# Four attention layers on eight cores: the order of turned tile and score on TensorE and VectorE in the dense layers

## The chip, the cores and the metric

The kernel runs on the 8 cores of one Trainium2 chip, each working alone on its share. The time is device microseconds of the slowest core for one execution of the whole kernel. Lower is better.

## What is computed

The input is x of shape (2, 32, 32, 768): two images of 1024 tokens. Four layers follow one another, each `x = x + attention(group_norm(x))` with 12 heads of 64 channels, cut here to what matters:

```
qkv  = gn(x) @ w_qkv + b;  q, k, v = split into heads
attn = softmax(q @ k.T * scale + rel_h + rel_w, axis=-1)
x    = x + (attn @ v) @ w_out + b_out
```

Layer 0 attends within a 7 x 7 window (two-dimensional, grouped keys). Layers 1, 2 and 3 are dense over all 1024 tokens; layers 1 and 3 add relative-position terms, layer 2 has none. All data are float32.

## The kernel before

Cores 0 to 3 take image 0, cores 4 to 7 image 1. Layers 0 to 2 are computed in full by each core of an image; in layer 3 a core computes only the 256 tokens that it owns. The kernel is written in raw engine programs: each engine (TensorE, ScalarE, VectorE, GpSimd = POOL, SyncE) has its own list of instructions in a hand-made order, and semaphores tie them together. An engine takes its list in order, so an instruction that waits holds back all behind it.

The class `Unit` holds one layer. Its `kind` is 0 for layer 0 (local), 1 for layers 1 and 2 (dense, all tokens), 2 for layer 3 (dense, own tokens). The attention of a layer is a loop over tiles of 128 queries of one head: 96 tiles in kinds 0 and 1 (12 heads of 8 tiles), 24 in kind 2. One loop step `s` works on several tiles at different stages:

- `score(s)` on TensorE (line 635) multiplies the queries of tile s by all keys into two PSUM banks. Numbers are split into a rounded high and a low part, so it takes 6 matmuls of 512 columns in layers 1 and 3, and 4 in layer 2, which stacks the low keys beside the high ones. It waits for `exp_done` of tile s-2 in kind 1 and of tile s-1 in kind 2 (`SCORES` tiles of PSUM).
- `reduce(s)` on VectorE (L1289) takes the negated row maximum; `exponential(s)` on ScalarE (L1002) writes the probabilities and the row sum; `invert(s)` on VectorE (L1294) takes the reciprocal; `scale(s)` on POOL (L1456) multiplies the probabilities by it.
- `turn(s-2)` on TensorE (L680; `TURN` is 2 in the dense kinds) transposes the scaled tile with 8 transposes into two PSUM banks, 4 in each. It waits for the scaling of that tile, and for each bank until the tile before has been read out of it: `read_turned` on ScalarE (L995) reads the first bank, `read_turned` on VectorE (L1304) the second.
- `values(s-6)` on TensorE (L723; s-4 in kind 2) multiplies the turned tiles by v, in groups of four tiles (two in kind 2), so in every fourth step of kind 1. `out_read` on ScalarE (L969) and `out_add` on VectorE (L1313) take the result in the step after.
- `fill(s)` weaves in the projections of the next pair of heads. In kind 1 a pair lasts 16 steps: in steps 0 to 5 and 8 to 13 of a period, 6 matmuls of v or of k (L443 to L445); in steps 6 and 7 the turning of v. Steps 14 and 15 have none, nor have steps 80 to 95 of a layer, when no pair is left. In kind 2 a pair lasts 4 steps with 18 matmuls each, and the last 4 steps have none. ScalarE and VectorE read these results (L882 and L887, L1210 and L1219) in their own `fill`, and ScalarE rounds a weight block (L847).

In each step the engines take these pieces in the following order. TensorE: fill, score, turn, values. ScalarE: out_read, fill, rounding of queries (L899), read_turned, exponential. VectorE, in the dense kinds: invert(s-1), out_add, fill, reduce(s), read_turned(s-2). POOL: scale(s-1), low parts of queries and weights. In a layer's last head, the pieces that prepare the output projection (L1012, L1320) are woven in too. The order within a step is written out by hand, in the loops at lines 756 and 1323.

What follows is the code that the diff touches.

Of the kernel before, what the change touches and what calls it, by code (L numbers as in the profile page):

```python
# [51 lines left out]
TURN = (6, 2, 2)  # L52
# [36 lines left out]
def key_tiles(kind, t):  # L89
    return range(max(t - 1, 0), min(t + 2, QT)) if kind == 0 else range(QT)  # L90


def key_place(kind, t, kt):

    return kt - t + 1 if kind == 0 else kt
# [123 lines left out]
def build(nc, xT_in, wq_in, wk_in, wv_in, wo_in, params_in, rel_in, rel_own_in,  # L219
          onehot_in, mask_in, ident_in, ind_in, indT_in, own_in, x_mid, out):  # L220
    with ExitStack() as ctx:
# [96 lines left out]
        def prob_of(kind, g, t):  # L318
            flat = probs[:].rearrange("p a b -> p (a b)")
            at = (g % PROBS[kind]) * PROB_COLS[kind]  # L320
            return flat[:, at:at + P * len(key_tiles(kind, t))]
# [12 lines left out]
        def bank_of(kind, g, b, cols):  # L334
            bank = g % 2 if kind == 0 else b
            return ptb[:, bank, cols.start - b * HALF:cols.stop - b * HALF]
# [68 lines left out]
        def _(pe):  # L405
# [31 lines left out]
            def unit(u):  # L437
                kind = u.kind
# [196 lines left out]
                def score(g):  # L635
                    p, t = divmod(g, HT[kind])
                    part, place = divmod(g, PARTS[kind])
                    kv = kv_at(kind, p)
                    if place == 0:
                        pe.wait_ge(S["s_low"], u.at("s_low", part + 1))  # L640
                    if g == 0 and RAISED["onehot_back"][u.layer]:
                        pe.wait_ge(S["onehot_back"], u.at("onehot_back", 3))
                    if t == 0:
                        pe.wait_ge(S["k_low"], u.at("k_low", 4 * (kv // 2) + 3 + kv % 2))
                    pe.wait_ge(S["exp_done"], u.at("exp_done", g + 1 - SCORES[kind]))
                    cols = slice(place * P, (place + 1) * P)
                    q_high, q_low = sa[:, part % 3, cols], sl[:, part % 3, cols]
                    bank = score_of(kind, g, t)
                    tiles = key_tiles(kind, t)
                    for at in range(0, P * len(tiles), HALF):  # L650
                        wide = min(HALF, P * len(tiles) - at)
                        keys = slice(tiles[0] * P + at, tiles[0] * P + at + wide)
                        psum = bank[:, at:at + wide]
                        if BARE[u.layer]:
                            pe.matmul(psum, q_high, ma[:, kv % 3, keys], start=True, stop=False)
                            mm = pe.matmul(psum, q_low, ma[:, kv % 3, keys], start=False, stop=True)
                            continue
                        pe.matmul(psum, q_high, ma[:, kv % 3, keys], start=True, stop=False)  # L658
                        pe.matmul(psum, q_low, ma[:, kv % 3, keys], start=False, stop=False)  # L659
                        mm = pe.matmul(psum, q_high, ml[:, kv % 3, keys], start=False, stop=True)  # L660
                    mm.then_inc(S["score_ps"], 1)

                def turn(g):
                    t = g % HT[kind]
                    prob = prob_of(kind, g, t)
                    pe.wait_ge(S["scaled"], u.at("scaled", g + 1))
                    if g == 0:

                        pe.wait_ge(S["v_done"], u.at("v_done", 2))
                    for b in range(BANKS[kind]):  # L670
                        if kind == 0:
                            name = ("read_act", "read_dve")[g % 2]
                            pe.wait_ge(S[name], u.at(name, g // 2))
                        else:
                            name = ("read_act", "read_dve")[b]
                            pe.wait_ge(S[name], u.at(name, g))
                        for i, kt in enumerate(key_tiles(kind, t)):
                            at = key_place(kind, t, kt) * P
                            if not kind or at // HALF == b:
                                mm = pe.transpose(bank_of(kind, g, b, slice(at, at + P)), prob[:, i * P:(i + 1) * P],  # L680
                                                  ident[:])
                        mm.then_inc(S["turned"], 1)
# [59 lines left out]
                def early_product(h):  # L742

                    if h == 0:
                        split_is_ready("o", 0)
                        if kind == 0:
                            pe.wait_ge(S["exp_done"], u.at("exp_done", u.tiles - 3))
                    else:
                        pe.wait_ge(S["exp_done"], u.at("exp_done", u.tiles))
                    for j in range(len(PAIR_STEP[kind])):  # L750
                        if h == 0:
                            pe.wait_ge(S["o_high"], u.at("o_high", j + 1))
                        product(0, h, j, (0, 2) if h == 0 else (0,))

                last_values = u.tiles + VALUE[kind] - OUT_TILES[kind]
                for s in range(u.last_steps()):
                    if kind < 2 and s in (u.tiles, last_values):
                        early_product(0 if s == u.tiles else 1)
                    fill(s)
                    if s < u.tiles:  # L760
                        score(s)
                    if 0 <= s - TURN[kind] < u.tiles:
                        turn(s - TURN[kind])
                    g = s - VALUE[kind]
                    if 0 <= g < u.tiles and g % OUT_TILES[kind] == 0:
                        values(g)
# [32 lines left out]
            for u in units:  # L799
                unit(u)  # L800
# [259 lines left out]
        def _(dve):  # L1060
# [129 lines left out]
            def unit(u):  # L1190
                kind = u.kind
# [13 lines left out]
                def k_read(n, h, e, bank):  # L1205
                    head = 2 * n + e
                    cols = slice(h * HALF, (h + 1) * HALF)
                    dve.wait_ge(S["k_high"], u.at("k_high", 4 * n + 2 * h + e + 1))
                    low_part = ma[D:P, head % 3, cols] if BARE[u.layer] else ml[0:D, head % 3, cols]
                    dve.scalar_tensor_tensor(low_part, bank[e * D:(e + 1) * D, :],  # L1210
                                             par[e * D:(e + 1) * D, u.layer % 2, 1, n:n + 1],
                                             ma[0:D, head % 3, cols].bitcast(F32), ALU.add, ALU.subtract) \
                        .then_inc(S["k_low"], 1)
# [59 lines left out]
                def fill(s):  # L1273
                    n, j = u.filling(s)
                    if n is None:
                        return
                    f = u.fill
                    for h in range(2):
                        if f.k[h][-1] == j:
                            for e in range(2):  # L1280
                                k_read(n, h, e, fill_bank(kind, "k", h))
                    for g in range(2):
                        if f.turns[g] == j:
                            v_read(n, g, fill_bank(kind, "turn", g))
# [12 lines left out]
                def read_turned(g):  # L1297
                    if kind == 0 and g % 2 == 0:
                        return
                    b = 0 if kind == 0 else 1  # L1300
                    cols = turned_cols(kind, g % HT[kind], b)
                    dve.wait_ge(S["turned"], u.at("turned", g * BANKS[kind] + b + 1))
                    dve.wait_ge(S["value_ps"], u.at("value_ps", (g - TURNED[kind]) // OUT_TILES[kind] + 1))
                    dve.tensor_copy(turned_of(kind, g, cols), bank_of(kind, g, b, cols)).then_inc(S["read_dve"], 1)  # L1304
# [18 lines left out]
                for s in range(u.last_steps() + 1):  # L1323
                    if kind < 2 and PAIR_STEP[kind].get(s - 1, 4) < 4:
                        pair_low(PAIR_STEP[kind][s - 1])
                    if kind == 0 and s < u.tiles:
                        reduce(s)
                    if 1 <= s <= u.tiles:
                        invert(s - 1)
                    if u.out_of(s - 1) is not None:  # L1330
                        out_add(u.out_of(s - 1))
                    fill(s)
                    if kind and s < u.tiles:
                        reduce(s)
                    if 0 <= s - TURN[kind] < u.tiles:
                        read_turned(s - TURN[kind])

                if kind == 2:
                    for c in range(CH):
# [240 lines left out]
```

## Time and profile before

| | us |
|---|---|
| median of 3 runs (lowest to highest) | 1618.78 (1602.87 to 1637.32) |
| the profiled execution | 1602.7 |
| its span on the slowest core | 1600.9 |
| TensorE busy | 1529.2 |
| VectorE busy | 881.8 |
| ScalarE busy | 818.5 |
| POOL busy | 552.6 |

The span is the time from the first to the last instruction of the slowest core; the spans of the eight cores lie between 1596.3 and 1600.9 us. Matmuls overlap, and their ends are modelled, so the time from one group's start to the next one's start says more than the duration of a row. In the rows further down, PE is TensorE, DVE is VectorE, ACT is ScalarE. The row maxima of layer 1's tiles start between 405 and 795 us, those of layer 2 between 929 and 1288 us, those of layer 3 between 1410 and 1570 us.

### The profile page before, as it was taken

What the parts mean: (1) busy time and instruction counts of PE and PEld (TensorE: products, weight loads), DVE (VectorE), ACT (ScalarE), POOL (GpSimd) and SP (SyncE); (2) the same over time, 40 slices, a digit from 0 to 9 for tenths busy, and PEclk for the clock granted to TensorE, in tenths of its full rate; (3) what the DMA queues carried; (4) which work ended last, traced back from release to release, by engine and by line L of the source; (5) the groups of instructions that cost most, each with busy time, mean ns of one, the idle gap of its engine ahead of it and who ended that gap; (6) DMA issues with size and microseconds to landing.
All of it is one profiled execution on the core that took longest, in us unless ns stands there. A gap on an engine that the chain in (4) does not pass through costs nothing. (4 is left out here: it accounts for less than half of the span.)

```text
span 1600.9 us, 22256 instructions; the slowest of 8 cores (1596.3 to 1600.9 us)
## 1 busy us (share of the span) xinstructions
PE 1529.2 (96%) x8380; PEld 1167.5 (73%) x8380; DVE 881.8 (55%) x1536; ACT 818.5 (51%) x1434; POOL 552.6 (35%) x500
## 2 busy tenths in 40 slices
PE   4999899999999999999999999999999999899997
PEld 4887677775777777777677876777776677778775
DVE  6346774624555565556646355666566756734442
ACT  2256772338565555556623456656566724544441
POOL 0365761120443343334312244344444321033220
PEclk9999999999999999999999999999999999999999
DMA  4510004320000000000042110000000022301002
GB/s 122 138 30 1 1 1 145 106 60 11 20 11 10 11 13 19 11 1 1 1 145 102 50 30 11 11 21 11 11 11 1 1 83 66 109 20 31 21 10 60
DMA packets 21065, 60.72 MB, mean 38 GB/s; under 512 B 3008, under 2 KB 4032, under 8 KB 20832
## 3 DMA queue, kind: packets, MB, share of 16 engines
q1 hardware_dynamic: 17808, 51.70, 10.9%
q10 hardware_dynamic: 3152, 7.61, 1.3%
q8 instruction: 68, 1.11, 0.3%
q14 instruction: 37, 0.30, 0.1%
HBM read 52.22 MB, written 7.08 MB: 37 GB/s over the span
## 5 line engine op out<-in xcount | busy, mean ns | idle before, releaser
L1456 POOL TENSOR_SCALAR probs<-probs,rinv 128x1024 f32<-128x1024 f32 (+2 forms) x312 | 297.9, 957 | 561.9 <-DVE rinv L1294 561.3
L1289 DVE TENSOR_REDUCE negmax<-scb 128x1 f32<-128x1024 f32 (+2 forms) x312 | 313.2, 1004 | 162.4 <-PE scb L660 134.8
L1002 ACT ACTIVATE probs<-scb,negmax 128x1024 f32<-128x1024 f32 (+2 forms) x312 | 294.1, 943 | 141.9 <-DVE negmax L1289 140.6
L680 PE MATMUL ptb<-ident,probs 128*128 128x128 f32 x1992 | 273.2, 274 | 22.7 <-DVE turned L1304 14.5
L680 PEld LDWEIGHTS ptb<-ident,probs 128*128 128x128 f32 x1992 | 232.1, 140 | 68.0 <-POOL probs L1456 21.3
L1414 POOL TENSOR_TENSOR wlow<-wraw,whigh 128x768 fp32r<-128x768 f32 x76 | 143.0, 1882 | 388.7 <-ACT whigh L847 388.7
L995 ACT ACTIVATE turned<-ptb 128x512 f32<-128x512 f32 (+2 forms) x264 | 150.7, 571 | 187.4 <-PE ptb L680 185.6
L723 PE MATMUL pvb<-turned,vop 128*64 128x256 f32 (+3 forms) x1386 | 225.5, 466 | 0.8 <-DVE turned L1304 0.8
L1304 DVE COPY turned<-ptb 128x512 f32<-128x512 f32 (+2 forms) x264 | 172.1, 652 | 5.5 <-PE ptb L680 4.8
L723 PEld LDWEIGHTS pvb<-turned,vop 128*64 128x64 f32 x1386 | 104.5, 136 | 89.2 <-issue 71.1
L443 PE MATMUL pjb<-xh,whigh 128*128 128x512 f32 x348 | 150.6, 433 | 2.4 <-ACT vt L887 1.4
L1294 DVE RECIPROCAL rinv<-rsum 128x1 f32<-128x1 f32 x312 | 50.3, 161 | 165.3 <-ACT probs L1002 164.5
L658 PE MATMUL scb<-ma,sa 128*128 128x512 f32 (+2 forms) x336 | 136.1, 405 | 4.9 <-ACT probs L1002 4.9
L847 ACT ACTIVATE whigh<-wraw 128x768 fp32r<-128x768 f32 x82 | 69.2, 844 | 136.5 <-PE scb L738 59.7
L445 PE MATMUL pjb<-xh,wlow 128*128 128x512 f32 x348 | 137.6, 395 | 0.0
L444 PE MATMUL pjb<-xl,whigh 128*128 128x512 f32 x348 | 136.9, 393 | 0.0
L660 PE MATMUL scb<-ml,sa 128*128 128x512 f32 (+2 forms) x336 | 126.0, 375 | 0.0
L659 PE MATMUL scb<-ma,sl 128*128 128x512 f32 (+2 forms) x336 | 125.1, 372 | 0.0
L1449 POOL TENSOR_TENSOR sl<-x,sa 128x512 fp32r<-128x512 f32 (+1 forms) x84 | 100.5, 1199 | 70.9 <-ACT sa L899 68.9
L443 PE MATMUL scb<-xh,whigh 128*128 128x512 f32 x288 | 116.2, 403 | 4.7 <-DVE xl L1117 3.5
L445 PE MATMUL scb<-xh,wlow 128*128 128x512 f32 x288 | 113.2, 393 | 0.0
L444 PE MATMUL scb<-xl,whigh 128*128 128x512 f32 x288 | 113.1, 393 | 0.0
(171 smaller groups left out, 2335.3 us busy)
## 6 DMA issues: line engine op xcount, KB each, us to landing
wraw<-wq_in SPq DMA_DIRECT2D x24, 384.0 KB, 3.9
wraw<-wo_in SPq DMA_DIRECT2D x24, 384.0 KB, 3.7
wraw<-wk_in SPq DMA_DIRECT2D x20, 384.0 KB, 3.1
wraw<-wv_in SPq DMA_DIRECT2D x20, 384.0 KB, 3.2
x_mid<-x ACTq DMA_DIRECT2D x12, 512.0 KB, 5.2
probs<-x_mid SPq DMA_DIRECT2D x12, 512.0 KB, 4.9
x<-xT_in SPq DMA_DIRECT2D x6, 512.0 KB, 10.5
x<-mask_in SPq DMA_DIRECT2D x6, 512.0 KB, 6.9
```

The lines of the kernel that those rows point to most:

```text
L443: pe.matmul(bank, w_high, xh[:, c, cols], start=(c == 0), stop=False)
L444: pe.matmul(bank, w_high, xl[:, c, cols], start=False, stop=False)
L445: return pe.matmul(bank, w_low, xh[:, c, cols], start=False, stop=(c == CH - 1))
L658: pe.matmul(psum, q_high, ma[:, kv % 3, keys], start=True, stop=False)
L680: mm = pe.transpose(bank_of(kind, g, b, slice(at, at + P)), prob[:, i * P:(i + 1) * P], ident[:])
L723: mm = pe.matmul(bank[side * D:(side + 1) * D, 0, run[0] * P:(run[-1] + 1) * P], vop[:, kv // 2 % 2, kt, kv % 2], src, start=not begun[sid ...
L995: act.activation(turned_of(kind, g, cols), bank_of(kind, g, 0, cols), ACT.Copy) \
L1002: act.activation(prob_of(kind, g, t), score_of(kind, g, t), ACT.Exp, bias=negmax[:, g % COLS:g % COLS + 1], accum_out=rsum[:, g % COLS:g % ...
L1289: dve.tensor_reduce(negmax[:, g % COLS:g % COLS + 1], score_of(kind, g, t), AX.X, ALU.max, negate=True).then_inc(S["max_done"], 1)
L1304: dve.tensor_copy(turned_of(kind, g, cols), bank_of(kind, g, b, cols)).then_inc(S["read_dve"], 1)
L1414: pool.tensor_tensor(wlow[:, slot], wraw[:, slot], whigh[:, slot].bitcast(F32), ALU.subtract) \
L1456: pool.tensor_scalar(prob, prob, rinv[:, g % COLS:g % COLS + 1], 1.0, ALU.mult, ALU.mult) \
```

## The change

In the dense kinds, TensorE takes `turn(s-2)` ahead of `score(s)` in each step, and VectorE takes `read_turned(s-2)` ahead of `reduce(s)`. For kind 0 the order on both engines stays as it was. No instruction, wait or buffer is added or left out.

```diff
@@ -757,10 +757,12 @@
                     if kind < 2 and s in (u.tiles, last_values):
                         early_product(0 if s == u.tiles else 1)
                     fill(s)
-                    if s < u.tiles:
+                    if kind == 0 and s < u.tiles:
                         score(s)
                     if 0 <= s - TURN[kind] < u.tiles:
                         turn(s - TURN[kind])
+                    if kind and s < u.tiles:
+                        score(s)
                     g = s - VALUE[kind]
                     if 0 <= g < u.tiles and g % OUT_TILES[kind] == 0:
                         values(g)
@@ -1330,10 +1332,10 @@
                     if u.out_of(s - 1) is not None:
                         out_add(u.out_of(s - 1))
                     fill(s)
+                    if 0 <= s - TURN[kind] < u.tiles:
+                        read_turned(s - TURN[kind])
                     if kind and s < u.tiles:
                         reduce(s)
-                    if 0 <= s - TURN[kind] < u.tiles:
-                        read_turned(s - TURN[kind])
```

## Rows read from the trace of the kernel before

A timeline row holds the start and the duration in us, the engine and line, the operation, its output and input tiles, and how many instructions the row stands for; in brackets, the idle time ahead of it and what ended that. A row by stretch holds the stretch and its length, then the busy us (and instructions) of PE, PEld, DVE, ACT and POOL, the granted clock as a share of full speed, the DMA share and GB/s.

**Rows 1.** Busy time by stretch: layer 1's filled heads, layer 2's last head.

```profile
405.00:677.00 272.00, 270.21 (x1522) 204.95 (x1521) 152.21 (x229) 152.97 (x253) 106.14 (x88) 1.00 0.05 14
...
1237.00:1290.00 53.00, 49.98 (x296) 33.31 (x295) 38.73 (x58) 36.31 (x61) 20.41 (x18) 1.00 0.00 1
```

**Rows 2.** Timeline of layer 1's fourth head, all engines; the fifth head's first maximum.

```profile
604.25 1.03 PE L680 MATMUL ptb<-ident,probs 128*128 128x128 f32 x8
604.45 1.22 DVE L1289 TENSOR_REDUCE negmax<-scb 128x1 f32<-128x1024 f32 x1 [0.27 <-PE scb L660]
...
605.04 0.48 PE L443 MATMUL pjb<-xh,whigh 128*128 128x512 f32 x1
...
606.50 0.39 PE L658 MATMUL scb<-ma,sa 128*128 128x512 f32 x1
...
607.01 0.16 DVE L1294 RECIPROCAL rinv<-rsum 128x1 f32<-128x1 f32 x1 [0.73 <-ACT probs L1002]
...
607.26 1.12 POOL L1456 TENSOR_SCALAR probs<-probs,rinv 128x1024 f32<-128x1024 f32 x1 [4.07 <-DVE rinv L1294]
...
607.87 1.04 PE L680 MATMUL ptb<-ident,probs 128*128 128x128 f32 x8
608.07 1.23 DVE L1289 TENSOR_REDUCE negmax<-scb 128x1 f32<-128x1024 f32 x1 [0.90 <-PE scb L660]
...
616.10 3.65 PE L723 MATMUL pvb<-turned,vop 128*64 128x512 f32 x16
...
619.68 0.50 PE L443 MATMUL pjb<-xh,whigh 128*128 128x512 f32 x1
...
677.16 1.22 DVE L1289 TENSOR_REDUCE negmax<-scb 128x1 f32<-128x1024 f32 x1 [0.90 <-PE scb L660]
```

**Rows 3.** Timeline of layer 2, last (bare) head, all engines.

```profile
...
1239.16 1.20 DVE L1289 TENSOR_REDUCE negmax<-scb 128x1 f32<-128x1024 f32 x1
...
1239.33 1.12 POOL L1456 TENSOR_SCALAR probs<-probs,rinv 128x1024 f32<-128x1024 f32 x1 [3.77 <-DVE rinv L1294]
...
1240.28 0.68 DVE L1304 COPY turned<-ptb 128x512 f32<-128x512 f32 x1
...
1240.51 1.16 PE L680 MATMUL ptb<-ident,probs 128*128 128x128 f32 x8 [0.21 <-POOL probs L1456]
...
1241.77 1.21 DVE L1289 TENSOR_REDUCE negmax<-scb 128x1 f32<-128x1024 f32 x1
...
1244.70 1.20 DVE L1289 TENSOR_REDUCE negmax<-scb 128x1 f32<-128x1024 f32 x1
...
1257.52 1.21 DVE L1289 TENSOR_REDUCE negmax<-scb 128x1 f32<-128x1024 f32 x1
```

**Rows 4.** Timeline of layer 1, steps 13 and 14; TensorE's waits in layer 2 (us, times, longest).

```profile
...
663.53 1.38 ACT L882 ACTIVATE ma<-pjb,par 64x512 fp32r<-64x512 f32 x2
...
665.80 0.60 ACT L995 ACTIVATE turned<-ptb 128x512 f32<-128x512 f32 x1
...
667.67 0.66 PE L680 MATMUL ptb<-ident,probs 128*128 128x128 f32 x4 [0.27 <-DVE turned L1304]
...
PE ptb L680 <- ACT turned L995: 3.5, 8, 0.5
PE ptb L680 <- DVE turned L1304: 2.5, 5, 0.5
```

**Rows 5.** Timeline of ScalarE, layer 1's first exponential.

```profile
406.51 1.28 ACT L1002 ACT_TABLE_LOAD   x1 [3.03 <-DVE negmax L1289]
```

**Rows 6.** Timeline of TensorE, layer 3's last four score steps.

```profile
1554.21 0.76 PE L658 MATMUL scb<-ma,sa 128*128 128x512 f32 x1 [3.05 <-ACT probs L1002]
...
1556.90 1.37 PE L680 MATMUL ptb<-ident,probs 128*128 128x128 f32 x8
...
1564.46 0.47 PE L658 MATMUL scb<-ma,sa 128*128 128x512 f32 x1 [1.83 <-ACT probs L1002]
...
1565.92 1.04 PE L680 MATMUL ptb<-ident,probs 128*128 128x128 f32 x8
```

## The prediction

> **What bounds the kernel now.** The page's busy table comes first: TensorE is busy nearly all of the span, so nothing gains unless its own work or its waits shrink. The mean mixes stages, so the second view is the busy time by stretch [rows 1]. Layer 1's steps with projection work woven in (405 to 677 us) hold 270.2 us of TensorE in 272, while the last head of layer 2, which has no such work, holds 50.0 in 53 with VectorE at 38.7. The reader is to see two regimes: "filled" heads, where TensorE has no slack, and "bare" heads at a layer's end, where something else sets the pace.
>
> The timeline of one filled step of layer 1 [rows 2] gives the prices, each from one start to the next. A tile's turn (8 transposes) takes 604.25 to 605.04 = 0.79; a fill (6 projection matmuls) 605.04 to 606.50 = 1.46; a score (6 matmuls) 606.50 to 607.87 = 1.37; a values group 616.10 to 619.68 = 3.58. Layer 2 has 4 matmuls in a score instead of 6, so I take 1.37 x 4/6 = 0.92. A head of 16 steps lasts 608.07 to 677.16 = 69.1, and its parts are 16 x (1.37 + 0.79) + 4 x 3.58 + 12 x 1.46 + 0.8 (two turns of v) = 67.2. TensorE loses 1.9 us a head today.
>
> The same rows give the latency that the change leans on. A score leaves TensorE at 604.25; the maximum starts 0.20 later, the reciprocal, behind the exponential, 2.56 after the maximum's start, the scaling 0.25 after that and lasts 1.12. With 0.06 from the scaling's end to the transposes (1240.45 to 1240.51 [rows 3]), a tile can be turned **4.0 us after its maximum starts**, 4.2 after its score ends.
>
> In the bare head [rows 3], the maxima stand 1239.16 to 1241.77 = 2.61 apart: maximum (1.12 to the next start), the read of a turned tile, VectorE's idle time of 0.73 until the exponential is over (as in [rows 2]), reciprocal, next maximum. The read of the turned tile lies inside the exponential and costs nothing. Four steps take 1244.70 to 1257.52 = 12.8, against 4 x (0.92 + 0.79) + 3.58 = 10.4 of TensorE work: this VectorE loop is the bound there.
>
> **The change part by part.** No instruction, byte or wait is added; two orders change in layers 1 to 3. Layer 0 has another kind and keeps its order.
>
> *TensorE: turn(s-2) ahead of score(s).* Before, two scores and two turns lay between the end of score(s-2) and turn(s-2), plus any fills and values. Now there are one turn and one score (2.16 in layer 1, 1.71 in layer 2), plus the values of s-2 or s-1 and the fills of s-1 and s. Against 4.2 that is enough with two fills (5.1 and 4.6) or with values (5.7 and more). It is too little in two of 16 steps of a filled head, and in bare steps. While the turn waits, score(s) stands behind it on TensorE, and behind that the values and the next fill; VectorE and ScalarE then wait for that score.
>
> At step 14 there is no fill, and the step before has the second half of the keys on ScalarE. With zero at the end of the fill of step 13, maximum(12) started at -1.26 (before: -2.05). ScalarE is in order: its exponential ends at 1.2, then two reads of keys and a weight rounding (663.53 to 665.80 = 2.27 [rows 4]), then the read of tile 11's first half, 0.6. Turn(12) needs that bank and starts at 4.15, where score(13) left TensorE at 2.16: a stall of 2.0. Before, the same spot showed a wait of 0.27, and lost some 0.5 with what the modelled ends hide. At step 6 the fill is only a turn of v (0.4): the exponential of step 4 ends at 1.2, a read of v (priced as half of the two reads of keys, 1.38) and a weight rounding take 1.6, the bank's read 0.6, so turn(4) starts at some 3.3 where TensorE was free at 2.56: 0.7. Net for layer 1: 2.0 + 0.7 - 0.5 = 2.2 a head. In layer 2 the scores are 0.45 shorter, and the stalls that much longer: 2.5 and 1.1, less the 1.2 a head that the turns wait for the two readers now (3.5 + 2.5 over five heads [rows 4]): 2.4. Five filled heads each: **11 + 12 us**. Bounds: -9 (last rival) to twice that (a like stall at step 10, where ScalarE reads keys too; a values group follows there and should cover it).
>
> *VectorE: the read of the turned tile ahead of the maximum.* In step s VectorE takes reciprocal(s-1), read(s-2), maximum(s). The read (0.61 net of overlap: 0.68, its neighbours overlap by 0.08) leaves the exponential's shadow and joins the loop: 2.61 + 0.61 = 3.22 us a step. In filled steps of layer 1 (3.62) TensorE still covers it; in those of layer 2 (0.79 + 1.46 + 0.92 = 3.17) it is 0.05 over, which the values steps give back. The bare head has no cover. With zero at the end of a values group in layer 1: maximum(3) starts at 2.36 behind its score. Turn(2) and score(4) end at 4.32, reciprocal(3) stands at 4.9, the read ends at 5.6: maximum(4) at 5.6. Turn(3) waits for 2.36 + 4.0 = 6.36, a stall of 2.0; maximum(5) is at 8.84. Turn(4) waits for 5.6 + 4.0 = 9.6, score and values follow: 9.6 + 0.79 + 1.37 + 3.58 = 15.3 for four steps. The same steps in layer 2 give 1.95, 5.19, 9.2 and 9.2 + 0.79 + 0.92 + 3.58 = 14.5. By the same arithmetic the order of before gives 12.55 and 12.4, and [rows 3] measured 12.8 in layer 2: the method reads 0.4 low. So +2.7 and +2.0 per four steps, four times each: **11 + 8 us**. Bounds: -13 (last rival) to 13 + 10, if the 0.4 by which the method reads low comes on top.
>
> *Small terms.* The first exponential of a layer loads its table, 1.28 [rows 5]; turn(0) then needs 4.2 + 1.28 = 5.5 after its score, with 4.3 (layer 1) and 3.9 (layer 2) of work between: 1.2 + 1.6. At each layer's end the last turn moves some 0.4 with its maximum: 0.9. Layer 3 has 18 projection matmuls in a step (three fills, 4.4), so all its waits are covered while they last; its last four steps wait for exponentials anyway (3.05 and 1.83 [rows 6]), and a turn now fills part of that: I take -1, bounds -2 to +2.
>
> Sum: 23 + 19 + 2.8 + 0.9 - 1 = 44.7, say **+44**. ScalarE's program and the DMA issue order don't change, and POOL's scaling only has less time to be done in.
>
> The profiled execution took 1602.7 us (span 1600.9 and 1.8 around it): 1602.7 + 44 = 1647. The three runs shown have a median of 1618.8, 16 above it, and I add half of that: **1655 us**.
>
> **What the idle gaps do to the clock.** In layer 3 TensorE waited 3.05 us, and the score after it took 1554.21 to 1556.90 = 2.69, near twice the 1.37 of other scores, so the clock stood at the lower of its two levels; after a wait of 1.83 the score took 1564.46 to 1565.92 = 1.46, at the upper one [rows 6]. My stalls of 2.0 to 2.5 lie between, nearer to 1.83, so I count none. [...]
>
> **Rivals.**
> - *Only the bare heads pay.* If the bank read on ScalarE comes earlier than I put it, the stalls of steps 6 and 14 are covered: 44 - 23 = +21, 1624 to 1632. For it: TensorE hardly waits there now. Against: ScalarE's queue is in order and its keys' reads lie just there [rows 4].
> - *The gaps drop the clock.* Ten gaps at step 14 and some eight in the bare heads, each with a score 2.69 - 1.37 = 1.3 dearer and a slow turn or values matmuls behind it, 1.65 in all: 18 x 1.65 = 30 more, 1685. For it the 3.05 gap, against it the 1.83 one.
> - *Faster: the earlier read frees the bank.* Today a bare values group waits for VectorE's read, which stands behind a maximum; ahead of it, the bank comes free 1.1 earlier. Were that what ends last, and not the loop of reciprocal, read, maximum and exponential, bare heads would fall to TensorE's own work (10.4 for 12.8, some 10 us in layer 2 and 3 in layer 1), and the 0.5 to 1.2 of step 14 would go (9): -22, 1581 to 1589. It decides where VectorE's 0.73 of idle time before the reciprocal is not in the way; [rows 2, 3] show that it is, in filled and bare steps.
>
> **How the numbers follow.** Forecast 0.68, bare heads only 0.20, clock 0.09, faster 0.03. Runs of this kernel differ enough that about 2%, 32 us, is what can be told from no change. Slower by over that: 0.68 + 0.09 = 0.77; within: 0.20; faster: 0.03. The range reaches down to the bare-heads case, 1625, and up past the clock case, 1690.
>
> **What would show it.** In the changed profile, maxima of a bare head should stand 3.2 apart instead of 2.6, and its four steps take 14.5 to 15.5; VectorE's idle time before the reciprocal grows from 0.73 to about 1.35. TensorE's turns should show waits of 2 us for ScalarE's read of the bank at step 14 of filled heads, and waits for POOL in bare ones. Filled heads of layer 1 should take 71 us instead of 69.1, layer 3 the same. I am wrong if filled heads keep 69.1, if bare maxima stay at 2.6, or if the granted clock falls in layers 1 and 2.

## The result, and the profile after

The changed kernel took 1660.02 us (median of 4 runs, 1647.60 to 1779.86), the kernel before 1610.87 beside it (median of 4, 1602.87 to 1637.32). The ratio is 1.0255, with a 95% interval of 1.016 to 1.0349: slower than before, while the interval leaves open whether by more than the 2% that can be told here. The profiled execution took 1649.28 us, with a span of 1647.5 on core 0; before it was 1602.7 and 1600.9. So the trace shows 46.6 us more, where the sum said 44. In some runs some of the cores show a lower granted clock and spans some per cent longer; the spans and rows quoted below are those of the other cores.

The time from a layer's first to its last row maximum says where they went: layer 1 390.2 before and 412.8 after, layer 2 359.2 and 383.8, layer 3 160.2 and 160.5 (core 5 before, core 0 after).

The first view is the timeline of core 0 in three places: layer 1's fourth head from its first maximum to the next head's, with the surroundings of step 14 (answers to [rows 2, 4]); four steps of layer 1's bare head; and the step with which layer 2's bare head begins (answers to [rows 3]).

```profile
615.13 1.23 DVE L1291 TENSOR_REDUCE negmax<-scb 128x1 f32<-128x1024 f32 x1 [0.29 <-PE scb L660]
...
672.69 0.84 ACT L849 ACTIVATE whigh<-wraw 128x768 fp32r<-128x768 f32 x1
673.56 0.69 DVE L1306 COPY turned<-ptb 128x512 f32<-128x512 f32 x1
673.56 0.60 ACT L997 ACTIVATE turned<-ptb 128x512 f32<-128x512 f32 x1
...
674.30 1.06 PE L680 MATMUL ptb<-ident,probs 128*128 128x128 f32 x8 [1.86 <-ACT turned L997]
...
686.41 1.23 DVE L1291 TENSOR_REDUCE negmax<-scb 128x1 f32<-128x1024 f32 x1 [0.28 <-PE scb L660]
...
769.98 1.23 DVE L1291 TENSOR_REDUCE negmax<-scb 128x1 f32<-128x1024 f32 x1 [0.38 <-PE scb L660]
...
785.72 1.23 DVE L1291 TENSOR_REDUCE negmax<-scb 128x1 f32<-128x1024 f32 x1 [0.37 <-PE scb L660]
...
1271.69 1.22 DVE L1291 TENSOR_REDUCE negmax<-scb 128x1 f32<-128x1024 f32 x1
...
1274.23 0.16 DVE L1296 RECIPROCAL rinv<-rsum 128x1 f32<-128x1 f32 x1 [1.33 <-ACT probs L1004]
1274.32 0.69 DVE L1306 COPY turned<-ptb 128x512 f32<-128x512 f32 x1
...
1274.92 1.21 DVE L1291 TENSOR_REDUCE negmax<-scb 128x1 f32<-128x1024 f32 x1
...
1275.67 1.09 PE L680 MATMUL ptb<-ident,probs 128*128 128x128 f32 x8 [2.24 <-POOL probs L1458]
```

A filled head now takes 615.13 to 686.41 = 71.3 us. At step 14 the transposes start after 1.86 us without work: ScalarE's copy of the first of the tile's two banks ended at 674.16, behind the weight rounding that started at 672.69. The same row before showed a wait of 0.27 [rows 4]. VectorE's copy of the second bank starts in the same moment, 673.56; that detail matters below. Four steps of layer 1's bare head take 769.98 to 785.72 = 15.7. The last five rows lie where layer 2's bare head begins, in steps without a fill: VectorE is idle for 1.33 us ahead of the reciprocal (0.73 in [rows 2]), because the read of the turned tile (1274.32) now stands between reciprocal and maximum instead of inside that gap, and the maxima are 1271.69 to 1274.92 = 3.23 apart, where [rows 3] had 2.61.

The second view is TensorE's waits by the line waited for (total us, times, longest), in layer 1's filled heads, its bare head, layer 2's filled heads and its bare head.

```profile
PE ptb L680 <- ACT turned L997: 11.5, 10, 1.9
...
PE ptb L680 <- POOL probs L1458: 7.6, 6, 1.8
PE ptb L680 <- ACT turned L997: 3.6, 3, 1.9
...
PE ptb L680 <- ACT turned L997: 15.1, 10, 2.4
...
PE ptb L680 <- POOL probs L1458: 8.8, 6, 2.2
PE ptb L680 <- ACT turned L997: 5.1, 4, 2.3
```

Filled heads wait twice each for ScalarE's copy, bare heads for GpSimd's scaling, as forecast. The bare heads also wait three and four times for ScalarE's copy, 3.6 and 5.1 us, which the forecast did not have. Before, the turns of layer 2 waited 3.5 and 2.5 us in all for the two readers [rows 4].

### The profile page after: what moved, and what is told of

It reads as the page before. It is cut to its first block and busy times, and to the rows that moved or that the text cites. A ratio compares the mean times of both kernels' runs of the same rounds, so it can differ in the third digit from the quotient of the medians.

```text
span 1647.5 us, 22256 instructions; the slowest of 8 cores (1639.2 to 1647.5 us)
## 1 busy us (share of the span) xinstructions
PE 1531.3 (93%) x8380; PEld 1162.4 (71%) x8380; DVE 885.0 (54%) x1536; ACT 807.2 (49%) x1434; POOL 553.3 (34%) x500
## 5 line engine op out<-in xcount | busy, mean ns | idle before, releaser
L1004 ACT ACTIVATE probs<-scb,negmax 128x1024 f32<-128x1024 f32 (+2 forms) x312 | 294.1, 943 | 394.4 <-DVE negmax L1291 390.2
L658 PE MATMUL scb<-ma,sa 128*128 128x512 f32 (+2 forms) x336 | 141.7, 422 | 3.7 <-ACT probs L1004 3.7
L443 PE MATMUL pjb<-xh,whigh 128*128 128x512 f32 x348 | 141.9, 408 | 1.1 <-ACT x L916 1.0
```

The source lines that it names most:

```text
L443: pe.matmul(bank, w_high, xh[:, c, cols], start=(c == 0), stop=False)
L1004: act.activation(prob_of(kind, g, t), score_of(kind, g, t), ACT.Exp, bias=negmax[:, g % COLS:g % COLS + 1], accum_out=rsum[:, g % COLS:g % ...
```

## The experiments

**One order at a time.** TensorE's edit alone (VectorE as before):

```diff
-                    if s < u.tiles:
+                    if kind == 0 and s < u.tiles:
                         score(s)
                     if 0 <= s - TURN[kind] < u.tiles:
                         turn(s - TURN[kind])
+                    if kind and s < u.tiles:
+                        score(s)
```

> Only TensorE's order is changed (turn ahead of score in the dense layers); VectorE keeps maximum, then read. My theory (the two edits hang together through the second bank): the maximum waits for a score, the read stands behind that maximum, and the next turn's second half waits for the read, so a step cannot be shorter than 0.2 + 1.12 + 0.61 + 0.06 + 0.39 + the score: 3.76 us in layer 1 (now 3.62) and 3.31 in layer 2 (3.17); four bare steps take 17.0 to 17.5 (layer 1) and 15.2 to 15.7 (layer 2). Sum: +60 to +80 us over the kernel before, so worse than both edits together (+47). Rival (the edits add up, TensorE's part being the stalls of the filled heads only): +25 to +28 us, filled steps as in the changed kernel, bare maxima back at 2.6.

Measured: 1702.0 us for the profiled run, span 1700.2, so 99 more than before and 53 more than the whole change. Layer 1's maxima stand 3.97 apart in plain steps of filled and of bare heads alike. The rows are VectorE's maxima in the timeline of this kernel, and then TensorE's waits in layer 1.

```profile
628.08 1.23 DVE L1291 TENSOR_REDUCE negmax<-scb 128x1 f32<-128x1024 f32 x1 [1.22 <-PE scb L660]
632.05 1.23 DVE L1291 TENSOR_REDUCE negmax<-scb 128x1 f32<-128x1024 f32 x1 [1.24 <-PE scb L660]
```

```profile
PE ptb L680 <- DVE turned L1306: 17.0, 19, 1.5
```

The maximum waits for a score that stands behind a turn, and the turn waits for a copy that stands behind the maximum before: the two orders belong together. The floor by that loop had been put at 3.76 and 3.31; it is 3.97 and 3.50, 0.2 more in both layers, and the time ran past the expected band by that and by drops of the clock in five heads, some 7 us on core 0.

VectorE's edit alone (TensorE as before):

```diff
                     fill(s)
+                    if 0 <= s - TURN[kind] < u.tiles:
+                        read_turned(s - TURN[kind])
                     if kind and s < u.tiles:
                         reduce(s)
-                    if 0 <= s - TURN[kind] < u.tiles:
-                        read_turned(s - TURN[kind])
```

> Only VectorE's order is changed (read of the turned tile ahead of the maximum); TensorE keeps score, then turn. My theory: the maximum now stands behind a turn that TensorE takes after the score, so it comes some 1.4 us later in filled steps, which TensorE's work still covers: heads of layer 1 about 70 us instead of 69.1, of layer 2 about 64 instead of 62.8. In bare heads the read joins VectorE's loop, 3.2 us a step, four steps 14.8 to 15.3 in layer 1 and 14.2 to 14.8 in layer 2, nearly as in the changed kernel. Sum: +25 to +32 us over before. Rival (the edits add up): +20 us, all of it in the bare heads. Rival (the read is not in the loop, the turns' waits alone cost time): no change.

Measured: 1635 to 1642 us of span on cores 0 to 3, some 40 more than before, above the band. Layers 1 and 2 gave their part (405.2 and 379.5 from first to last maximum). What was missed is layer 3, 167.2 instead of 160.2. The rows are its last maxima, and VectorE's copy ahead of the third.

```profile
1590.29 1.22 DVE L1289 TENSOR_REDUCE negmax<-scb 128x1 f32<-128x1024 f32 x1
1596.04 1.22 DVE L1289 TENSOR_REDUCE negmax<-scb 128x1 f32<-128x1024 f32 x1
...
1601.24 0.69 DVE L1304 COPY turned<-ptb 128x512 f32<-128x512 f32 x1 [2.49 <-PE ptb L680]
1601.85 1.22 DVE L1289 TENSOR_REDUCE negmax<-scb 128x1 f32<-128x1024 f32 x1
```

They stand 5.8 apart where the kernel before has 4.3: there a score waits for the exponential of the tile just before, and the maximum now stands behind the copy, which waits 2.49 us for a turn that TensorE takes behind that score.

**One kind of step at a time.** Both edits, only in filled steps (as here) or only in the bare head of layers 1 and 2 (`s >= 80`):

```diff
+                    turn_ahead = kind == 1 and s < 80
-                    if s < u.tiles:
+                    if not turn_ahead and s < u.tiles:
                         score(s)
                     if 0 <= s - TURN[kind] < u.tiles:
                         turn(s - TURN[kind])
+                    if turn_ahead and s < u.tiles:
+                        score(s)
```

VectorE's loop is split in the same manner.

> Both edits, but only in layers 1 and 2 and there only in steps 0 to 79 (the heads with projection work); the last 16 steps of these layers and layer 3 as before. My theory: +25 to +28 us over before, filled heads 71.3 and 65.1 as in the changed kernel, bare four steps at 12.8 to 13.1. Rival (only the bare heads pay): 0 to +5.

> Both edits, but only in the last 16 steps (80 to 95) of layers 1 and 2; all else as before. My theory: +18 to +22 us over before, bare four steps at 15.9 and 15.1, filled heads at 69.1 and 62.8. Rival (only the filled heads pay): 0 to +5. With e3 it should make up the whole change but for layer 3, where I expect nothing.

Measured: filled steps alone 1630.8 us for the profiled run (median of 4 runs 1642.06, ratio 1.0239, interval 1.0106 to 1.0373: slower, and again open whether by more than 2%), spans of 1621 to 1629 against 1596 to 1601 before, so 25 to 28 more; filled heads 71.3 and 65.0, bare heads 50.1 and 49.1 as before. Bare heads alone: 1616 to 1622 us of span on cores 0, 1 and 4 to 7, some 20 more; the bare heads take 60.1 and 56.8 to 59.1, the filled ones 69.1 and 62.8. Both came as expected, and the two parts add up to the whole (28 + 20 against 46.6 on the slowest cores). "Only the bare heads pay" is out: filled heads pay the larger part.

**What holds a filled head.** The prediction laid the stall of step 14 on ScalarE's late copy. First ScalarE alone copies ahead of its filling:

```diff
+                    if kind == 1 and 0 <= s - TURN[kind] < u.tiles:
+                        read_turned(s - TURN[kind])
                     fill(s)
...
-                    if 0 <= s - TURN[kind] < u.tiles:
+                    if kind != 1 and 0 <= s - TURN[kind] < u.tiles:
                         read_turned(s - TURN[kind])
```

> The changed kernel, and in layers 1 and 2 ScalarE reads its half of the turned tile ahead of that step's filling (key reads, weight rounding) instead of behind it. My theory of step 14 is that the turn waits for two readings of the bank, ScalarE's and VectorE's, and that VectorE's stands behind its own key read, which itself waits for ScalarE's key read: moving ScalarE's alone then leaves the second half of the turn waiting nearly as long. Expected: a filled head of layer 1 at 71.0 to 71.3 us (71.3 in the changed kernel), 0 to 4 us off the whole time, and turns that wait for VectorE's copy where they waited for ScalarE's. The rival, that ScalarE's late reading is the whole stall as the prediction told it: step 14 gives back 1.3 to 2 us a filled head, ten heads, 13 to 20 us.

Then VectorE too, with the same edit in its loop:

> The changed kernel, and in layers 1 and 2 both ScalarE and VectorE read their halves of the turned tile ahead of that step's filling. Theory (both readings hold the bank at step 14): the wait there falls from about 2.0 us to the 0.6 us that GpSimd's scaling leaves, a filled head of layer 1 goes from 71.3 to about 69.7 and of layer 2 from 65.1 to about 63.4, the bare heads stay where they are, and the whole comes down by 13 to 18 us. Rival (the scaling by GpSimd is what ends that wait, and the readings only end last in the records): no head gets shorter by more than 0.4 us, and the whole by less than 4 us.

The rows are TensorE's waits in layer 1's filled heads of the first of these kernels (core 4).

```profile
PE ptb L680 <- DVE turned L1308: 6.4, 5, 1.3
PE ptb L680 <- POOL probs L1460: 3.2, 6, 1.2
```

ScalarE alone: the waits for its copy are gone and five waits for VectorE's copy of the second half stand in their place, one a head. Heads without a drop of the clock take 71.0 instead of 71.3. The span came out near 1652 on cores 4 to 7, 56 more than before on the same cores, not 0 to 4 us less than the changed kernel: in three of five filled heads of layer 1 on core 4 the clock fell (72.2 and 72.6 in two of them, 69.3 for 68.0 in the first), which the expectation had not counted.

With both copies early a head of layer 1 takes 607.42 to 677.19 = 69.8 (rows of VectorE in this kernel, core 4), and layer 2's turns wait for the scaling alone (TensorE's waits in its filled heads).

```profile
607.42 1.23 DVE L1293 TENSOR_REDUCE negmax<-scb 128x1 f32<-128x1024 f32 x1
...
677.19 1.22 DVE L1293 TENSOR_REDUCE negmax<-scb 128x1 f32<-128x1024 f32 x1
```

```profile
PE ptb L680 <- POOL probs L1462: 10.3, 11, 1.7
PE pjb L529 <- ACT vt L889: 2.8, 5, 0.6
PE pjb L443 <- DVE vop L1223: 2.3, 5, 0.5
```

So layer 1 behaves as the theory says: the two banks, each held by its reader, cost 1.5 of the 2.2 us a head; of the other 0.7 a later run's shorter copy takes 0.3, and what the rest is stays open. Layer 2 doesn't: its heads stay at 65.0 to 65.1, though the 15.1 us of waits for ScalarE's copy are gone. Others have taken their place. The turns wait 10.3 us for the scaling, and the readings of v, which this edit puts behind the copies, hold TensorE for 2.8 and 2.3 more. That is 15.4 us in all, against 15.1 and 1.7 for the scaling in the changed kernel, so this run does not show a head of layer 2 without stalls. The span is 36 us above before's on cores 4 to 7, where the changed kernel is 47 above: 11 less, not 13 to 18. Some 7 of them are layer 1's; the rest is that no filled head of layer 2 shows a drop of the clock on core 4 any more, where the changed kernel had four.

**Layer 2's other limit.** VectorE's copy is cut to 128 of its 512 columns, first in the bare heads (as here), then also in each layer's filled heads from the second on (`g >= 16`):

```diff
                     dve.wait_ge(S["value_ps"], u.at("value_ps", (g - TURNED[kind]) // OUT_TILES[kind] + 1))
+                    if kind == 1 and g >= 80:
+                        cols = slice(cols.start, cols.start + (cols.stop - cols.start) // 4)
                     dve.tensor_copy(turned_of(kind, g, cols), bank_of(kind, g, b, cols)).then_inc(S["read_dve"], 1)
```

> The changed kernel, and in the bare head of layers 1 and 2 VectorE's copy of the turned tile takes the first 128 of its 512 columns (the other 384 stay what an older tile left, so the attention output of that head is not the reference's). As the prediction told it, the copy of 0.69 us is what lengthens VectorE's round from 2.61 to 3.24: with a copy of about 0.3 the maxima would stand 2.85 apart, some 4 to 5 us less a bare head, 8 to 11 us off the whole. The rival is a second round nearly as long, which the turn's place on TensorE makes by itself: reciprocal to turn 1.44 us, turn and score 1.96 us in layer 2 and 2.42 in layer 1, then the maximum and the exponential some 2.75, 6.15 and 6.6 us for two steps, 3.1 and 3.3 a step: then the maxima stand 3.1 apart in layer 2 and stay at 3.25 in layer 1, and the whole comes down by 0 to 4 us.

The rows are maxima of the two bare heads, layer 1 and then layer 2 (core 4).

```profile
769.60 1.22 DVE L1291 TENSOR_REDUCE negmax<-scb 128x1 f32<-128x1024 f32 x1
773.36 1.23 DVE L1291 TENSOR_REDUCE negmax<-scb 128x1 f32<-128x1024 f32 x1 [0.84 <-PE scb L660]
776.20 1.22 DVE L1291 TENSOR_REDUCE negmax<-scb 128x1 f32<-128x1024 f32 x1
...
1301.23 1.23 DVE L1291 TENSOR_REDUCE negmax<-scb 128x1 f32<-128x1024 f32 x1 [0.29 <-PE scb L656]
1304.07 1.22 DVE L1291 TENSOR_REDUCE negmax<-scb 128x1 f32<-128x1024 f32 x1
1307.27 1.23 DVE L1291 TENSOR_REDUCE negmax<-scb 128x1 f32<-128x1024 f32 x1 [0.28 <-PE scb L656]
```

The maxima no longer come at one pace: 2.84, then 3.76 in layer 1, a pair in 6.60; 2.84 and 3.20 in layer 2, a pair in 6.04. The rival's 6.6 and 6.15 were for just these pairs. Every other maximum now waits for its score, which stands behind a turn, and the turns of layer 1's bare head wait for the scaling (five times) or for ScalarE's copy (three times). The bare heads give back 1.3 us in layer 1 and the span some 1 to 2 us. So a second loop of nearly the same length, reciprocal, scaling, turn, score, maximum, exponential over two steps, lies right below VectorE's round; a shorter copy alone does not undo the loss.

> The changed kernel, and in layers 1 and 2, from each layer's second head on, VectorE's copy of the turned tile takes the first 128 of its 512 columns (the other 384 stay what an older tile left, so the attention output of those heads is not the reference's). It asks what lengthened the filled heads of layer 2 from 62.8 to 65.1 us. Theory: the copy in VectorE's round, in every step and with no help from the stalls of TensorE; a copy shorter by 0.4 us then takes 0.4 off each of some six steps in which that round is last, and a head of layer 2 comes to 62.5 to 63.5. Rival, the prediction's own account: the stalls at steps 6 and 14, for ScalarE's late reading of the bank, carry it; ScalarE's reading is not touched, so a head stays at 64.7 to 65.1. Both expect a filled head of layer 1, where the stall of step 14 is on the path, at 70.3 to 71.3 (71.3 in the changed kernel), and bare heads as in the run before, 58.8 and some 56.

The rows are three intervals of a layer 2 head (core 1) and TensorE's waits in layer 2's filled heads.

```profile
1123.85 1.23 DVE L1291 TENSOR_REDUCE negmax<-scb 128x1 f32<-128x1024 f32 x1 [0.25 <-PE scb L656]
1128.75 1.22 DVE L1291 TENSOR_REDUCE negmax<-scb 128x1 f32<-128x1024 f32 x1
1131.59 1.21 DVE L1291 TENSOR_REDUCE negmax<-scb 128x1 f32<-128x1024 f32 x1
1136.93 1.23 DVE L1291 TENSOR_REDUCE negmax<-scb 128x1 f32<-128x1024 f32 x1 [0.31 <-PE scb L656]
```

```profile
PE ptb L680 <- ACT turned L997: 14.8, 10, 2.4
```

The shorter copy takes 0.4 off each step in which VectorE's round is last (4.90 and 2.84 here, 5.29 and 3.23 in the changed kernel), and the step behind the stall takes it back (5.34 against 4.49): heads of layer 2 last 64.9, layer 1's 71.3. The theory that the copy alone carries layer 2 falls, the heads lie in the band of its rival, and the stalls are there with 14.8 us. (The whole time, 1653.7 to 1706.5 us, says nothing here: some cores took 150 us from layer 1's last to layer 2's first maximum and others 133, a stretch that the edit doesn't touch.)

So neither edit alone shortens a head of layer 2. The last run of this group has both, the early copies and the short one:

> The changed kernel with both edits of the two runs before it together: ScalarE and VectorE read the turned tile ahead of the filling in layers 1 and 2, and from each layer's second head on VectorE's copy takes 128 of its 512 columns (the other 384 stay what an older tile left, so the attention output of those heads is not the reference's). Taking away the stalls alone left a filled head of layer 2 at 65.0, shortening VectorE's round alone at 64.9. Theory: two limits of nearly equal length stand side by side there, the bank that is read late and VectorE's round, and either holds the head at 65; with both eased it comes to 62.8 to 63.8, and a filled head of layer 1 to 69.0 to 69.6. Rival: a third limit that neither run touched (the scaling by GpSimd between reciprocal and turn) holds the head at 64.6 or more.

Measured: 63.3 to 63.7 a head in layer 2, from the second head on and on all eight cores, and 69.5 in layer 1. Both lie in the theory's bands. The waits of TensorE's turns in layer 2's filled heads (core 5) fall to this:

```profile
PE ptb L680 <- POOL probs L1464: 6.8, 7, 1.7
```

With the copies early, the short copy is worth some 1.4 us a head, and by itself nothing: VectorE's round and what TensorE waits for stand side by side. How much of layer 2's 65.0 with early copies is the late bank itself, and how much the later readings of v, stays open. The spans of the cores, 1622.8 to 1657.5 us, lie too far apart to say what the whole gained.

**Layer 3 alone**, both edits with `kind == 2` as condition.

> Both orders changed in layer 3 alone; layers 1 and 2 as before. The prediction took 1 us off layer 3 (bounds 2 off to 2 more), and the changed kernel showed its first to last maximum at 159.0 instead of 160.0 to 160.2 on six cores, and 160.4 on two. Expected: layers 1 and 2 at 390.2 and 359.2 from first to last maximum as before, layer 3 at 159.0 on most cores, and a whole time that can't be told from before's. Rival: layer 3 gained only as layers 1 and 2 sent it off at another moment; then it stays at 160.0.

Measured: 1603.1 us against 1602.96 before; layers 1 and 2 at 390.2 and 359.2. Layer 3 takes 159.1 on two cores, 160.3 to 160.7 on five and 163.6 on one; the expected "most cores" did not come. Its first 16 intervals last 116.8 instead of 116.0, and the last seven 42.3 instead of 44.0 on the two, where the score after the last long wait no longer comes at the lower clock. But that 44.0 has a drop of the clock in it. On core 0, the one core of the kernel before whose clock held there, the last seven last 42.7 and layer 3 158.7; on the seven others layer 3 takes 160.0 to 163.2. So where the clock holds, the new order takes 0.3 us more (159.0 for 158.7), and what looked like a gain of 1 us is the drop that did not come. It came on seven of eight cores before, on two of eight in the changed kernel and on six of eight here, so that the order itself makes it rarer is not shown, and the rival fits better.

No run points to a version that beats both kernels: the altered ones still have 69.5 to 71.3 against 69.1 in layer 1's filled heads, and layer 3's 1 us comes and goes with the clock.

## Why the prediction came out as it did

The forecast was 1655 us (range 1625 to 1690), and 1647 for the profiled execution; measured 1660.02 and 1649.28. Both came nearer than the steps deserve. Eight of the 1655 us were a guess at the spread between runs, and a median of four runs between 1647.6 and 1779.9 that falls 5 us away is luck. In the sum, the terms of layers 1 and 2 were some 2 us too high, and drops of the clock, counted as nothing, brought 4.2 on core 0. By its steps:

- *Filled heads, layer 1: 2.2 us a head.* Measured 2.2 (69.1 to 71.3). Of the stall of 2.0 at step 14 the trace shows 1.86, of the 0.7 at step 6 it shows 0.45. The cause was named only by half: VectorE's copy comes as late as ScalarE's, behind its key reads, and moving ScalarE's alone put another name to the wait and hardly changed the time.
- *Filled heads, layer 2: 2.4 us a head.* Measured 2.2 (62.8 to 65.0) where the clock held. The size came near, partly as two terms were off against each other: the stalls are 2.37 and 0.65, not 2.5 and 1.1, and the waits taken off are 1.0 a head, not 1.2, as the 3.5 us of [rows 4] hold the bare head too (2.5 and 2.5 in the filled ones). The reason was incomplete. The text had VectorE's round "0.05 over, which the values steps give back". The runs showed it as a limit beside the stalls: with the copies early a head still takes 65.0, with the round shorter 64.9, with both 63.3 to 63.7.
- *Bare heads: 11 and 8 us.* Measured 60.1 - 50.0 = 10.1 in layer 1, and in layer 2 57.0 - 49.1 = 7.9 on core 7; on the other cores 8.3 to 10.5, where the clock fell. Four steps of layer 1 took 15.7 and not 15.3, off by the 0.4 by which the method was said to read low; before they took 13.0 to 13.6, where the same arithmetic gave 12.55, so it reads low in both orders and the growth is some 2.4 rather than 2.7. The maxima are 3.23 to 3.25 apart (forecast 3.22), VectorE's idle time is 1.33 (1.35).
- *Start of a layer.* A first head grew by 3.5 (64.5 to 68.0) and 3.3 (59.1 to 62.4). Forecast were 1.2 + 2.2 = 3.4 and 1.6 + 2.4 = 4.0.
- *Layer 3: 1 us less.* On six of the changed kernel's cores it is 159.0 to 159.1; on core 0, which ended last, 160.5. This step failed: where the clock held, layer 3 took 158.7 before and 159.0 after, and where it fell, 160.0 and more before and 160.4 to 160.5 after. The turn does fill part of the wait (the 3.05 us became 0.68 and 1.86), but the order costs 0.3, and the 1 us on six cores is luck of the clock as far as the runs show.
- *The clock: none counted.* This step failed, and by a sign that the prediction itself had named, as the granted clock fell in layer 2 (0.98 on core 4, below). It leaned on two waits of one core, and of its stalls of "2.0 to 2.5" the 2.5 lies nearer to 3.05 than to 1.83. In layer 1, with gaps of 1.84 to 1.87, one of the forty filled heads of the eight cores lost time by it (core 7, 72.9 for 71.3). In layer 2, with gaps of 2.35 to 2.38, it was 14 of forty. By core, none to four of the five filled heads there took 1.4 to 1.7 more (66.5 to 66.7 for 65.0), so layer 2 lasts 379.5 on core 7 and 387.8 on core 4. On core 0 it lasts 24.6 more than before; the terms said 12 + 8 + 1.6 = 21.6, and one filled head (1.6) and the bare one (59.6 against 57.0) had a drop. Of the clock rival, the price of 1.65 a gap held and its mechanism is real; that all eighteen gaps would pay it, 30 us, was far too many.

The other rivals: "only the bare heads pay" is ruled out by the run of filled steps alone. The faster rival is out as well: the bare heads got longer by 10.1 and 7.9 us, with VectorE's reciprocal waiting 1.33 us where it waited 0.73.

## What to carry to other kernels

When an operation is moved ahead on an engine that works in order, follow its inputs through every engine's order, not only through its own: here the readers of two banks each stood behind their own filling, and easing one only handed the wait to the other. When a head, a step or a loop lasts as long as the sum said, that doesn't prove the reason; ease one suspect at a time and then both, since two limits of nearly equal length can hide each other, and see which new waits an easing edit brings. And a half of a reordering can cost more than the whole (99 us against 46.6), so the two orders should be judged together.

## What the runs showed of the hardware

The same wait did not always bring the clock down. The rows are TensorE's turns at step 14 in the changed kernel: one of layer 1 on core 7, then, all in layer 2, two of the five on core 7 and two of core 4's, with what follows the second. The last row is core 0's score in layer 3 of the kernel before.

```profile
528.65 1.74 PE L680 MATMUL ptb<-ident,probs 128*128 128x128 f32 x8 [1.84 <-ACT turned L997]
...
1000.77 1.06 PE L680 MATMUL ptb<-ident,probs 128*128 128x128 f32 x8 [2.37 <-ACT turned L997]
1065.81 1.06 PE L680 MATMUL ptb<-ident,probs 128*128 128x128 f32 x8 [2.37 <-ACT turned L997]
...
998.26 1.94 PE L680 MATMUL ptb<-ident,probs 128*128 128x128 f32 x8 [2.35 <-ACT turned L997]
...
1064.82 1.06 PE L680 MATMUL ptb<-ident,probs 128*128 128x128 f32 x8 [2.36 <-ACT turned L997]
...
1066.18 0.60 PE L655 MATMUL scb<-ma,sa 128*128 128x512 f32 x1
1066.58 0.63 PE L656 MATMUL scb<-ma,sl 128*128 128x512 f32 x1
1067.14 4.86 PE L723 MATMUL pvb<-turned,vop 128*64 128x512 f32 x16
...
1551.64 0.47 PE L658 MATMUL scb<-ma,sa 128*128 128x512 f32 x1 [3.05 <-ACT probs L1002]
```

The busy time by stretch has layer 2's filled heads as follows, core 4 and then core 7 (columns as in [rows 1]).

```profile
949.00:1262.00 313.00, 298.11 (x1684) 218.74 (x1682) 179.42 (x274) 177.09 (x304) 124.32 (x103) 0.98 0.04 11
...
949.00:1262.00 313.00, 295.76 (x1704) 218.51 (x1704) 183.70 (x279) 180.50 (x307) 126.88 (x105) 1.00 0.04 12
```

On core 7 five such waits were followed by transposes of 1.06 us and a granted clock of 1.00 over the stretch. On core 4, after waits as long, the transposes themselves took 1.94 twice (998.26 is one, at the lower level of 1.2 GHz), and another time came at full pace and only the third score matmul behind them slowed down (0.60 and 0.63, and a values group of 4.86 where 3.65 is usual [rows 2]). In the kernel with TensorE's edit alone two waits of 1.51 and 0.50 us in one turn were enough (score matmuls of 0.63 behind them). At step 14 of layer 1 in the changed kernel, gaps of 1.84 to 1.87 us left the clock up in 39 of forty heads, and on core 7 one of 1.84 was followed by transposes of 1.74. In layer 3 of the kernel before, a wait of 3.05 us stood ahead of the same score on all eight cores: on seven the score slowed down, as in [rows 6], and on core 0 it came at full pace (0.47). So in these traces the length of a gap did not decide by itself. The Trainium skill ("TensorE: Matmul & The Clock Gate", section "What's actually happening") says that the activity is judged in a rhythm of the chip that doesn't begin with the kernel. That would fit gaps of one length with either outcome, but no run here tests it.
